# Layer 0's language bias in spare rows of the adapter's second product, and a residual without gathered rows

## The diff under test

The 64 unused rows of the third chunk of `ad_hid` get, instead of zeros, a 1 in the row of the token's language (row 64 + language) and 0 elsewhere, copied from `lang_mask`; for this `row_lang` of these rows becomes the row's number less 64, which needs the small load `early`. The ten rows of b2 are copied into rows 64 to 73 of the third chunk of `w2`, so the second product adds b2 by itself. The second product waits for one more step of VectorE. The residual adds `x_tok` to the product; the wait for the gathered rows stands ahead of scale and shift. The fillers ahead of the norm's transposes go from 72 to 50.

```diff
@@ -67,7 +67,7 @@
     return (7, 7, 8, 8)[i - 8] if i < 12 else i - 3
 
 
-FILLERS = {"first inputs": 40, "layer 0 norm": 72, "layer 0 router": 10, "slot rows": 16, "expert choice": 45, "dispatch": 34, "slots": 6, "rows": 20, "softmax": 38,
+FILLERS = {"first inputs": 40, "layer 0 norm": 50, "layer 0 router": 10, "slot rows": 16, "expert choice": 45, "dispatch": 34, "slots": 6, "rows": 20, "softmax": 38,
            "sum over lags": 19, "layer 2 norm": 50, "modulation": 7, "gated rows": 16, "layer 3 router": 6}
 NEG = -1.0e30
 FAR = -(2.0 ** 100)
@@ -721,7 +721,7 @@
                     mm(dst, w1[:, k * P:k * P + rows], x_ch[:, cols], start=True, stop=True).then_inc(ad_ready, 1)
             pe.wait_ge(loaded["l0_small"], 16)
             for h in range(HALVES):
-                pe.wait_ge(adhid_ready, 3 * (h + 1))
+                pe.wait_ge(adhid_ready, 3 * (h + 1) + 1)
                 for t in range(4 * h, 4 * h + 4):
                     dst = psum[:, 6 + h, (t % 4) * C:(t % 4 + 1) * C]
                     tok = slice(t * P, (t + 1) * P)
@@ -1574,13 +1574,20 @@
             for j in range(BPT):
                 rows = slice(j * S, (j + 1) * S)
                 ts(lang_tok[rows, :], ids_f[rows, j:B:BPT], 2.0, None, ALU.mult).then_inc(langtok_ready, 1)
-            nc.vector.memset(ad_hid[LCH[2]:P, 2, :], 0.0)
+            dve.wait_ge(loaded["early"], 16)
+            spare = slice(LCH[2], P)
+            chain(ts(row_lang[spare, 2:3], pidx[spare, :], -float(LCH[2]), None, ALU.add))
             chain(tt(lang_mask[:, :, :], bc(ids_f[:, 0:B], 1, 3), bc(row_lang[:, :], 2, B), ALU.is_equal))
+            nc.vector.tensor_copy(ad_hid[spare, 2, :].rearrange("p (b s) -> p b s", s=S), bc(lang_mask[spare, 2, :], 2, S))
             for h in range(HALVES):
                 for k, rows in enumerate(LCH):
                     dve.wait_ge(adrelu_ready, 3 * h + k + 1)
                     own = ad_hid[0:rows, k, h * HALF:(h + 1) * HALF].rearrange("p (b s) -> p b s", s=S)
                     tt(own, own, bc(lang_mask[0:rows, k, 16 * h:16 * (h + 1)], 2, S), ALU.mult).then_inc(adhid_ready, 1)
+                if h == 0:
+                    dve.wait_ge(loaded["l0_small"], 16)
+                    nc.vector.tensor_copy(field("l0_small", "w2")[LCH[2]:LCH[2] + LANGS, 2 * C:3 * C],
+                                          field("l0_small", "table")[0:LANGS, 0:C]).then_inc(adhid_ready, 1)
 
             dve.wait_ge(loaded["l2_decay"], 16)
             blend = field("l2_decay", "blend")
@@ -1588,6 +1595,7 @@
             ts(bl[:, :], blend, bl_max[:, :], None, ALU.subtract).then_inc(blend_ready, 1)
             def affine0(h):
                 tiles = slice(4 * h, 4 * h + 4)
+                dve.wait_ge(rows_loaded[h], 64)
                 chain(tt(res0[:, tiles, :], lang_rows[:, tiles, 1, :], res0[:, tiles, :], ALU.mult))
                 tt(c0[:, tiles, :], lang_rows[:, tiles, 2, :], res0[:, tiles, :], ALU.add).then_inc(norm_ready, 1)
 
@@ -1595,11 +1603,9 @@
 
                 tiles = slice(4 * h, 4 * h + 4)
                 dve.wait_ge(loaded["x_tok"], 16)
-                dve.wait_ge(rows_loaded[h], 64)
-                chain(tt(lang_rows[:, tiles, 0, :], lang_rows[:, tiles, 0, :], x_tok[:, tiles, :], ALU.add))
                 dve.wait_ge(adapt_ready, h + 1)
                 chain(tt(res0[:, tiles, :], psum[:, 6 + h, :].rearrange("p (t c) -> p t c", c=C),
-                         lang_rows[:, tiles, 0, :], ALU.add))
+                         x_tok[:, tiles, :], ALU.add))
                 layer_stats(lambda t: res0[:, t, :], range(4 * h, 4 * h + 4))
 
             residual0(0)
```

## What the kernel has to compute

```python
def _L0_cond_ref(hidden_states, language_ids, W1, b1, W2, b2, gamma, beta):   # W1 (10,128,32), W2 (10,32,128)
    w1 = W1[language_ids]
    w2 = W2[language_ids]
    h = jnp.einsum('bsh,bha->bsa', hidden_states, w1) + b1[language_ids][:, None, :]
    h = jax.nn.relu(h)
    adapted = jnp.einsum('bsa,bah->bsh', h, w2) + b2[language_ids][:, None, :]
    x = hidden_states + adapted
    mean = jnp.mean(x, axis=-1, keepdims=True)
    var = jnp.mean(jnp.square(x - mean), axis=-1, keepdims=True)
    normed = (x - mean) * jax.lax.rsqrt(var + LN_EPS)
    return normed * gamma[language_ids][:, None, :] + beta[language_ids][:, None, :]
...
x = x + _L0_ffn_ref(_L0_cond_ref(x, itok_B_0_8, ...), ...)   # router, top 2 of 16 experts, capacity 4
...                                                        # three more layers
```

## The kernel as it stood

| | before |
|---|---|
| time, median of 3 | 278.15 us (277.79 to 279.51) |
| profiled execution: its own time | 278.14 us |
| profiled execution: span in the trace | 276.3 us |
| TensorE matmul busy | 257.7 us (93%), fillers among it |
| VectorE busy | 172.9 us (63%) |
| ScalarE busy | 115.6 us (42%) |
| GpSimd busy | 112.4 us (41%) |
| mean granted TensorE clock | 0.975 |
| chain that ended last | PE 69%, DVE 19%, issue 3%, ACT 3%, POOL 3%, DMA 2% |

### One profiled run, no edit

The page is one execution under the profiler, slowest core; times in us unless marked ns, Lnnn a source line. Parts: engine busy times, 40 slices in busy tenths (PEclk is TensorE's granted clock), DMA queues, the critical chain, the costliest instruction groups (busy, mean ns, idle before and its releaser), DMA issues.

```text
span 276.3 us, 5489 instructions
## 1 busy us (share of the span) xinstructions
PE 257.7 (93%) x2115; PEld 208.3 (75%) x2115; DVE 172.9 (63%) x451; ACT 115.6 (42%) x202; POOL 112.4 (41%) x133
## 2 busy tenths in 40 slices
PE   8997999998979989999899999889999999999994
PEld 6596989875668868999735474636788889988994
DVE  4777775367786756674579755532975556556554
ACT  2632254166581513553467133684753222232220
POOL 3730008945960087789842977000033303311000
PEclk9998699997799999999999999999999999999999
DMA  6949981600002450110112221000000000000002
GB/s 172 313 116 432 425 348 26 282 2 1 0 5 81 129 182 23 30 30 2 31 56 59 61 57 48 2 0 2 0 1 2 0 0 4 0 0 2 0 0 76
DMA packets 12569, 20.73 MB, mean 75 GB/s; under 512 B 1720, under 2 KB 9528, under 8 KB 11648
## 3 DMA queue, kind: packets, MB, share of 16 engines
q1 hardware_dynamic: 11648, 17.95, 18.5%
q0 software_dynamic: 896, 2.44, 3.0%
HBM read 19.29 MB, written 1.10 MB: 74 GB/s over the span
## 4 chain that ended last, share of the span: by engine, by line
PE 69%; DVE 19%; issue 3%; ACT 3%; POOL 3%; DMA 2%; DVEq 0%
PE psum L1285 10%; PE psum L702 6%; PE psum L704 6%; PE psum L703 6%; PE psum L1036 5%; PE psum L1049 4%; DVE pos_rows_b L1747 3%; PE psum L709 3%; POOL big L562 3%; PE psum L1120 2%; DMA big<-in_l_small,lang_tok 2%; PE psum L896 1%; PE psum L798 1%; PE psum L820 1%; PE psum L1170 1%
## 5 line engine op out<-in xcount | busy, mean ns | idle before, releaser
L1535 ACT ACTIVATE big<-psum,sb_l_small 128x512 f32<-128x512 f32 x32 | 21.9, 689 | 43.8 <-PE psum L704 43.7
L2017 DVE SCALAR_TENSOR_TENSOR big<-psum,sb_l_small,big 128x512 f32<-128x512 f32 x32 | 23.9, 751 | 15.5 <-ACT big L1535 15.4
L702 PE MATMUL psum<-x_hi,w_hi 128*128 128x512 f32 x72 | 31.0, 430 | 0.2 <-DVE x_lo L1972 0.2
L1285 PEld LDWEIGHTS psum<-sb_l_down,big 128*128 128x128 f32 x256 | 29.6, 192 | 0.5
L1285 PE MATMUL psum<-sb_l_down,big 128*128 128x128 f32 x256 | 29.7, 275 | 0.0
L709 PEld LDWEIGHTS psum<-ones_h 128*128 128x128 bf16 x389 | 26.5, 108 | 3.6 <-issue 2.4
L577 POOL CAST w_hi<-sb_l_gatefc 128x256 fp32r<-128x256 f32 x8 | 3.2, 400 | 64.1 <-PE psum L704 64.0
L709 PE MATMUL psum<-ones_h 128*128 128x128 bf16 x389 | 28.0, 237 | 1.0 <-DVE ones_h L1566 1.0
L704 PE MATMUL psum<-x_hi,w_lo 128*128 128x512 f32 x72 | 28.6, 397 | 0.0
L703 PE MATMUL psum<-x_lo,w_hi 128*128 128x512 f32 x72 | 28.6, 397 | 0.0
L2035 DVE SCALAR_TENSOR_TENSOR x_tok<-psum,gate,x_tok 128x128 f32<-128x128 f32 x64 | 18.0, 345 | 13.6 <-PE psum L1285 13.6
(11 more groups left out here) (403 smaller groups left out, 554.6 us busy)
## 6 DMA issues: line engine op xcount, KB each, us to landing
sb_l_w<-in_l_w SPq DMA_DIRECT2D x2, 2048.0 KB, 14.5
sb_l_w<-in_subj_w SPq DMA_DIRECT2D x32, 64.0 KB, 1.8
sb_l_gatefc<-in_l_gatefc SPq DMA_DIRECT2D x1, 1024.0 KB, 4.8
sb_l_proj<-in_l_proj SPq DMA_DIRECT2D x1, 1024.0 KB, 7.8
sb_l_down<-in_l_down SPq DMA_DIRECT2D x1, 1024.0 KB, 20.1
sb_l_gatefc<-in_l_gate SPq DMA_DIRECT2D x1, 1024.0 KB, 4.9
sb_l_proj<-in_l_up SPq DMA_DIRECT2D x1, 1024.0 KB, 8.0
pos_rows_a<-slot_of_token SPq DMA_DIRECT2D x4, 256.0 KB, 4.0
```

What stands on the lines that cost most here:

```text
L702: mm(dst, w_hi[:, buf, w], x_hi[:, cols], start=True, stop=False)
L1285: last = mm(psum[:, 4 + h, (t % 4) * C:(t % 4 + 1) * C], hid[:, 0, (e % 2) * 2 + k, t * P:(t + 1) * P], field("l3_down", "down")[:, at:at ...
L1535: nc.scalar.activation(silu3[:, u % 2, :], psum[:, u % 2, :], ACT.Silu, bias=field("l3_small", "gate_b")[:, e * FCH3 + k:e * FCH3 + k + 1] ...
L2017: stt(hid[:, 0, (e % 2) * 2 + k, halves[h]], psum[:, 2 + u % 2, :], field("l3_small", "up_b")[:, e * FCH3 + k:e * FCH3 + k + 1], silu3[:, ...
```

## Timing with the edit

The kernel now needs 0.9% less time.

| | before | after |
|---|---|---|
| time, median | 278.81 us (276.09 to 281.66, 20 executions) | 277.86 us (274.05 to 279.51, 20 executions) |
| ratio after : before | | 0.991, 95% interval 0.9882 to 0.9938 |
| profiled execution: time, span | 278.14 us, 276.3 us | 275.32 us, 273.5 us |
| TensorE matmul busy | 257.7 us | 256.0 us |
| VectorE busy | 172.9 us | 170.8 us |

By this ratio the kernel became faster by 0.9% (0.6 to 1.2%), some 2.5 us: 0.009 x 278.81. The ratio leaves out executions more than 1.5% above the fastest of their kernel, three of the 20 before and eight of the 20 after; over all 20 the means are 278.90 and 277.39 us, 1.5 us apart, and the medians 0.95 us.

What follows compares the result with a forecast made beforehand. The prediction took layer 0's norm to be bound by VectorE, waiting for the gathered language rows, with TensorE's clock as second cost: 278.15 - 2.55 - 1.3 = 274.3 us, range 272.7 to 276.2.

Steps and rivals of the forecast that it cites:

- The first term of the sum: Layer 0's norm, second half: without add and wait, the residual's sum starts at 16.41 instead of about 18.97, 2.55 us less.
- the added work on VectorE costs nothing: Layer 0, VectorE: subtract, broadcast copy and ten-row copy fall in gaps ahead of 10.79 us; nothing counted for them.
- The second term: TensorE ahead of layer 0's norm transposes: idle falls from 1.92 to 0.6 us, the clock holds, 1.3 us less.
- Later stages shift along: Behind layer 0's front: later stages move earlier with it, so 2.55 and 1.3 us come off the whole time.
- the clock's part: The 1.3 us expected from TensorE's clock holding at layer 0's second-half transposes and router; without it 275.6 us.
- The strongest way to slower: Layer 0's 64 expert products: the clock falls there instead, adding 7.5 us to 275.6, ending at 283.1 us; slower 0.03.

## Review

### Why the prediction was right on the wait and wrong on the clock

The main cause of the gain is that VectorE no longer waits for the gathered rows, nor adds them, ahead of the residual's sum. Before, the second half's sum began 8.19 us after the adapter's product began; after the change it was 5.73 us, in all five profiles of kernels without that wait and add. The transposes behind it came 2.46 us earlier, 14.26 to 11.8 us after the product. By the ratio the time fell by 0.9%, about 2.5 us, and by 0.95 us on the median of all executions. That 2.5 us is close to 2.46 us proves nothing by itself, as what the clock gave and took elsewhere is in it too.

- The first term of the sum, 2.55 us for the add and the wait, held: 2.46 us from the product, 2.64 us on the clock of the trace. Its working was incomplete: it had the sum start when the product ends, and left out that VectorE must first be through with the first half. In the changed kernel both came together, the product's end at 16.23 us and the last instruction of the first half at 16.25; in the kernel before that instruction came at 16.85. It came early enough because the change takes an add and 0.71 us of waiting out of the first half too, which the prediction did not count: here it came out right by luck.
- The wait's size differs between executions. With the wait alone put back the rows held the second half's sum for 0.39 us, and it came 0.49 us later from the product; the time, at 0.996 of the kernel before (0.991 to 1.0013), can be told neither from that kernel's nor from the changed one's. In the kernel before the wait was 1.24 us. So part of the gain is the wait; how much is the add alone was not measured.
- That the added work on VectorE costs nothing held as far as can be seen. The broadcast copy took 0.69 us, the copy of the ten rows 0.23 us. The product began at 10.61 to 11.34 us in the five profiles without wait and add, and at 10.79 and 11.38 us in the two with them.
- The second term failed: the step "expect the clock to hold: 1.3 us less", counted through to the end. The idle ahead of the transposes shrank to 0.69 us, as estimated at 0.6, and in the profiled execution the front gained 3.97 us, both terms. But the clock fell all the same, at 24.8 us behind the router, and again at 192 us at the start of layer 3's experts, where 1.1 us of that lead went. This last fall does not need the change: six of eight profiles have it, one of them of the kernel before with only its fillers changed; the profile of the kernel before that was read does not have it. In a second execution of the changed kernel the clock fell ahead of the second half's transposes (3.84 us for them and the router instead of 2.44), and in a third it held through the front and fell from 50 to 60 us, where 3.67 us went. The 1.3 us was read from one execution, and is not a fixed cost of this place.
- "Later stages shift along" failed with it. From the copy of the router's logits to the 64 small matmuls at the end of layer 0 they did, in 21.4 to 21.5 us in all eight profiles. But from those matmuls to the end, where the program is the same in all, it took from 226.0 to 231.0 us: other stretches meet the half clock.
- So the predicted 274.3 us was reached in some executions (the lowest were 274.05 and 274.06), and with 72 instead of 50 fillers in the changed kernel in one of 274.28 us, where the clock held through layer 0 and at layer 3's experts and the whole 3.8 us of span arrived. The median was 277.86 us, outside the range of 272.7 to 276.2; the range had allowed for the clock's part missing (275.6), but not for falls further on.
- The strongest way to slower, a fall of the clock in layer 0's expert products that was to cost 7.5 us, did not come there. A fall right behind them, between 50 and 60 us, did, in two profiles, and cost 3.67 us in the one that was worked out.
- Fewer fillers were not the cause: with 50 instead of 72 in the kernel before, alone, the idle ahead of the transposes grew to 2.84 us and the time rose by 0.9% (ratio 1.0094, 1.0038 to 1.0151). Whether 50 or 72 is better with the change is not settled: 72 gave 0.998 (0.9934 to 1.0026).

Left open is why so much of the front's lead is lost. From the 64 small matmuls to the end the kernel before took 226.0 us, and 227.2 us with 50 fillers; the changed kernel took 227.2, 230.4 and 230.9 us, and 226.0 and 231.0 us with 72 fillers. It may be the draw of each execution, or the earlier front itself may bring more falls behind it; with two profiles on the one side this is not shown either way. By how much the spread of the kernel before (276.09 to 281.66 us) is the same thing is argued, not shown.

The Trainium skill, "TensorE: Matmul & The Clock Gate", section "What's actually happening", says that the monitor which sets the clock does not restart with the kernel, so that one kernel pays for a different number of slow matmuls in different runs. The traces fit it: in three profiles of the changed kernel the clock first fell at 24.8 us, between 22 and 24, and just before 50. They do not show the reason.

### What to carry to other kernels

Keep a saved wait or instruction on the path apart from what the clock seems to give. Even the wait is worth only what it lasts in an execution (1.24 us in one here, 0.39 in another). What the clock seems to cost in one profile differed from one execution to the next: forecast it as a spread, from several profiles, and look at where the half clock could land next. To see what a change does at its place, measure from a fixed event inside the kernel (here the product's first matmul): the start of the transposes repeated to 0.01 us where the times of the kernel spread over 5 us. What reaches the end is another question, and only the times answer it. And ask of each gathered operand when it is first needed: small tables can ride in the unused rows of a product that runs anyway.

### What the runs showed of the hardware that was not expected

- The clock fell with TensorE busy: in one profile of the changed kernel it was busy for 3.00 of the 3.00 us from 47 to 50, and the granted clock went to 0.50 just before 50, in the middle of 64 matmuls of 64x32. The Trainium skill, "TensorE: Matmul & The Clock Gate", section "HAM oscillation — how this bites in real kernels", lays such falls to gaps in which TensorE idles. Here busy time in the profile was no protection, and the measurement decides.
- At half clock four matmuls of 128x512 took 3.62 us instead of 1.91. 38 fillers, the clock rising before their end, took 3.35 instead of 2.29.
- What half clock cost hung on whether TensorE set the pace. It cost 3.67 us at the end of layer 0, from 50 to 60 us, and 0.1 us from 24.8 to some 28 us, while TensorE ran fillers beside VectorE's choice of experts (21.48 us from the copy of the logits to the end of layer 0's experts, against 21.37 to 21.39 with the clock full).
- A 64x1024 copy with a broadcast source took 0.69 to 0.86 us on VectorE in six profiles, less than the memset of the same size that it replaced, 0.91 us in both profiles that have it.
